# A two-layer gated cross-attention kernel: no warm-up of TensorE, both key halves begun together, FFN clips ahead of the LayerNorm factor

**Profiler page.** The page is one execution under the profiler, slowest core; times in us unless marked ns, Lnnn a source line. Parts: engine busy times, 40 slices in busy tenths (PEclk is TensorE's granted clock), DMA queues, the critical chain, the costliest instruction groups (busy, mean ns, idle before and its releaser), DMA issues.

```text
span 379.4 us, 5155 instructions; the slowest of 8 cores (376.9 to 379.4 us)
## 1 busy us (share of the span) xinstructions
PE 367.3 (97%) x1861; PEld 302.6 (80%) x1861; DVE 298.3 (79%) x450; ACT 249.9 (66%) x425; POOL 67.8 (18%) x50
## 2 busy tenths in 40 slices
PE   7899999999999999999999999999988999999995
PEld 6687777887778787878787878988967997887774
DVE  1658647649877798989898989796799979889785
ACT  2626523254684889798898795962573888898941
POOL 1003114000301010101181435831711000000000
PEclk9899999999999999999999999999999999999999
DMA  7992723367951995989997667875910995956001
GB/s 176 282 340 80 250 82 105 111 229 182 308 172 18 335 292 175 279 221 315 268 318 190 228 159 244 218 202 171 287 40 0 232 294 182 220 184 212 0 1 50
DMA packets 23082, 72.57 MB, mean 191 GB/s; under 512 B 2640, under 2 KB 4000, under 8 KB 23056
## 3 DMA queue, kind: packets, MB, share of 16 engines
q1 hardware_dynamic: 23056, 72.24, 63.8%
HBM read 71.77 MB, written 0.46 MB: 190 GB/s over the span
## 4 chain that ended last, share of the span: by engine, by line
PE 76%; DVE 10%; ACT 8%; DMA 2%; issue 1%; POOL 1%; SPq 0%; DVEq 0%; ACTq 0%
PE bank L675 16%; PE bank L676 16%; PE bank L677 16%; PE bank L855 5%; PE bank L686 4%; PE bank L682 4%; PE bank L683 4%; PE bank L875 3%; PE bank L872 2%; DVE w_lo L1121 2%; PE bank L873 2%; ACT probs L1068 2%; DMA c_raw<-ctxT 2%; ACT probs L1072 2%; DVE wf_lo_values L1139 1%
## 5 line engine op out<-in xcount | busy, mean ns | idle before, releaser
L1121 DVE TENSOR_TENSOR w_lo<-w_raw,w_hi 128x1024 fp32r<-128x1024 f32 (+3 forms) x128 | 140.0, 1128 | 22.0 <-ACT w_hi L1018 17.6
L1018 ACT ACTIVATE w_hi<-w_raw 128x1024 fp32r<-128x1024 f32 (+3 forms) x127 | 121.3, 989 | 27.6 <-DMA w_raw<-wq 9.7
L675 PE MATMUL bank<-w_hi,xT 128*112 128x512 f32 (+1 forms) x148 | 55.7, 376 | 0.0
L677 PE MATMUL bank<-w_hi,xT 128*112 128x512 f32 (+1 forms) x148 | 55.6, 376 | 0.0
L676 PE MATMUL bank<-w_lo,xT 128*112 128x512 f32 (+1 forms) x144 | 54.0, 375 | 0.0
L675 PE MATMUL bank<-w_hi,cT 128*125 128x512 f32 (+1 forms) x120 | 47.4, 395 | 2.7 <-DVE w_lo L1121 2.7
L676 PE MATMUL bank<-w_lo,cT 128*125 128x512 f32 (+1 forms) x120 | 46.7, 389 | 0.0
L677 PE MATMUL bank<-w_hi,cT 128*125 128x512 f32 (+1 forms) x120 | 46.5, 388 | 0.0
L1068 ACT ACTIVATE probs<-bank,nmax 112x487 f32<-112x487 f32 x48 | 31.4, 667 | 5.3 <-DVE nmax L1272 5.0
L665 POOL TENSOR_SCALAR probs<-probs,rinv 112x487 f32<-112x487 f32 x12 | 8.3, 689 | 129.5 <-DVE rinv L1277 129.5
L677 PEld LDWEIGHTS bank<-w_hi,xT 128*112 128x112 f32 x148 | 25.8, 174 | 5.8
(11 more groups left out here) (173 smaller groups left out, 690.2 us busy)
## 6 DMA issues: line engine op xcount, KB each, us to landing
w_raw<-wo SPq DMA_DIRECT2D x44, 512.0 KB, 6.9
w_raw<-wq SPq DMA_DIRECT2D x32, 512.0 KB, 7.0
w_raw<-wq SPq DMA_DIRECT2D x16, 384.0 KB, 6.9
w_raw<-wv SPq DMA_DIRECT2D x8, 512.0 KB, 5.9
w_raw<-wf SPq DMA_DIRECT2D x8, 512.0 KB, 5.9
w_raw<-wk SPq DMA_DIRECT2D x7, 512.0 KB, 11.6
w_raw<-wv SPq DMA_DIRECT2D x8, 384.0 KB, 4.7
wf_raw_values<-wf SPq DMA_DIRECT2D x5, 512.0 KB, 6.4
```

What stands on the lines that cost most here:

```text
L675: pe.matmul(out, stat[0], mov[0], start=start, stop=False)
L677: return pe.matmul(out, stat[1], mov[0], start=False, stop=stop)
L1018: act.activation(high_of(slab)[:, begun:], raw_of(slab)[:, begun:], ACT.Copy).then_inc(w_high, 1)
L1121: return dve.tensor_tensor(out, raw, f32(high), ALU.subtract)
```

**Old kernel.**

| what | value |
| --- | --- |
| median of 3 runs | 380.34 us (379.79 to 397.72) |
| the profiled execution | 381.31 us, span of its slowest core 379.4 us |
| PE busy | 367.3 us, 97% of the span |
| DVE busy | 298.3 us, 79% |
| ACT busy | 249.9 us, 66% |
| POOL busy | 67.8 us, 18% |
| HBM read | 71.77 MB, 190 GB/s over the span |
| the chain that ended last | PE 76%, DVE 10%, ACT 8%, DMA 2%, POOL 1% |

**Reference program.**

```python
x = x + tanh(g_xattn[0]) * L0_xattn(layernorm(x), ctx)   # 32 heads of 128, 8 KV heads, RMS norm of q and k
x = x + tanh(g_ffn[0])   * L0_ffn(layernorm(x))          # scaled and clipped as for FP8, 1024x1024
x = x + tanh(g_xattn[1]) * L1_xattn(layernorm(x), ctx)   # 16 heads of 96, 4 KV heads
x = x + tanh(g_ffn[1])   * L1_ffn(layernorm(x))          # 8 routed adapters of rank 16

def L0_xattn(latents, context):          # latents 112x1024, context 375x1024 for each core
    kv = concatenate([context, latents])
    q = rms_norm(latents @ Wq) * q_norm_w
    k = rms_norm(kv @ Wk) * k_norm_w
    v = kv @ Wv
    return softmax(q @ k.T / sqrt(128)) @ v @ Wo     # by groups of 4 query heads

def L0_ffn(x):
    x_scale = 448 / max(max(abs(x)), 1e-12)          # one maximum over all of x
    w_scale = 448 / max(max(abs(W)), 1e-12)
    return clip(x * x_scale, -448, 448) @ clip(W * w_scale, -448, 448) / (x_scale * w_scale)
```

**Patch.** The 12 warm-up products of TensorE on the identity at the start are gone. The keys of layer 0 begin with a new step, KF, for each of the first two context tiles: products for both halves c, before the next tile. The first half of the second half's slab (FIRST, 1) is therefore loaded and split early as well. After it the halves' slabs alternate, x is loaded ahead of the fourth pair of context tiles, and the latent products (KX) and transposes (KT) stand elsewhere among them. GpSimd's clips of FFN slabs 5 and 6 stand ahead of its LN, and no longer wait for x_spread. VectorE's clip of slab 7 moves from place 412 of the schedule to 399. The last output columns are cut 256, 512, 256 instead of 384, 384, 256. The tables HIGHS_AT and LOWS_AT are new as well (not shown).

```diff
--- before.py
+++ after.py
@@ -24,7 +24,7 @@
-WARM = 12
+WARM = 0
...
-UP_COLS = (slice(0, 384), slice(384, 768), slice(768, HID))
+UP_COLS = (slice(0, 256), slice(256, 768), slice(768, HID))
...
     L0, L1 = LAYERS
-    put("FIRST", 0)
-    put("CH", 0)
-    put("CH", 1)
+    for m in range(2):
+        put("FIRST", m)
+        put("CH", m)
     for i in range(1, PAIRS):
+        if i == PAIRS - 1:
+            put("LN", 0)
+            put("XN", 0)
         put("CH", 2 * i)
         put("CH", 2 * i + 1)
-    put("LN", 0)
-    put("XN", 0)
-    for c in range(CHUNKS):
-        for j in range(PAIRS):
-            multiply(("wk0", c, j), "KV", "k", c, j)
-            if (c, j) == (0, PAIRS - 1):
-                turn_x(0)
-            if (c, j) == (1, 0):
-                for i in range(PAIRS):
-                    multiply(("wk0", 0, i), "KX", 0, i)
-                put("KN", 0, CT)
-                put("KS", 0, CT)
-                multiply(("wk0", 1, 0), "KX", 1, 0)
-            if c == 1:
-                if j in (1, 2):
-                    for t in (2 * j - 2, 2 * j - 1):
-                        put("KT", 0, t)
-                        put("KH", 0, t)
-        tiles = KVT if c else CT
-        for t in range(tiles):
+    def normed_keys(c, tiles):
+        for t in tiles:
             put("KN", c, t)
             if t:
                 put("KS", c, t - 1)
-        put("KS", c, tiles - 1)
+        if tiles[-1] == (KVT if c else CT) - 1:
+            put("KS", c, tiles[-1])
+
+    def turned_keys(c, tiles):
+        for t in tiles:
+            put("KT", c, t)
+            put("KH", c, t)
+
+    for m in range(2):
+        multiply(("wk0", m, 0), "KF", m)
+    multiply(("wk0", 0, 1), "KV", "k", 0, 1)
+    multiply(("wk0", 1, 1), "KV", "k", 1, 1)
+    multiply(("wk0", 0, 2), "KV", "k", 0, 2)
+    turn_x(0)
+    multiply(("wk0", 0, 3), "KV", "k", 0, 3)
+    normed_keys(0, range(CT))
+    for i in range(PAIRS):
+        multiply(("wk0", 0, i), "KX", 0, i)
+    put("KN", 0, CT)
+    put("KS", 0, CT)
+    for i in range(2):
+        multiply(("wk0", 1, i), "KX", 1, i)
+    turned_keys(0, range(2))
+    multiply(("wk0", 1, 2), "KV", "k", 1, 2)
+    turned_keys(0, range(2, KVT))
+    multiply(("wk0", 1, 3), "KV", "k", 1, 3)
+    normed_keys(1, range(KVT))
     for j in range(PAIRS):
         multiply(("wv0", 0, j), "KV", "v", 0, j)
         tops(j)
...
@@ -257,10 +268,10 @@
     for h in range(2):
         output(L0, L0.groups - 1, h)
     final_output(L0, range(2, G))
+    put("WP", 5)
+    put("WP", 6)
     put("LN", 1)
     put("XN", 1)
-    for k in range(5, KS - 1):
-        put("WP", k)
     for j in range(PAIRS):
         if j == PAIRS - 1:
             turn_x(1)
...
-    412,
+    399,
...
@@ -594,19 +606,26 @@
                 sp.dma_start(c_raw[:, k, :], io["ctxT"][:, k, :]).then_inc(c_loaded[k], 16)
 
 
-            sp.dma_start(raw_of(ring[0])[:, 0:BANK], source(ring[0])[:, 0:BANK]).then_inc(first_loaded, 16)
-            load_context(0)
-            sp.dma_start(raw_of(ring[0])[:, BANK:SLAB], source(ring[0])[:, BANK:SLAB]).then_inc(loaded[0], 16)
-            load_context(1)
-            for i in range(1, PAIRS):
-                load(i)
-                load_context(2 * i)
-                load_context(2 * i + 1)
+            for m in range(2):
+                sp.dma_start(raw_of(ring[m])[:, 0:BANK], source(ring[m])[:, 0:BANK]).then_inc(first_loaded[m], 16)
+                load_context(m)
+            for m in range(2):
+                sp.dma_start(raw_of(ring[m])[:, BANK:SLAB], source(ring[m])[:, BANK:SLAB]).then_inc(loaded[m], 16)
+            load(2)
+            load_context(2)
+            load_context(3)
+            load(3)
+            load(4)
+            load_context(4)
+            load_context(5)
             sp.dma_start(x_sb[:], io["x"]).then_inc(x_loaded, 16)
+            load(5)
+            load_context(6)
+            load_context(7)
             sp.dma_start(small[:], io["small"]).then_inc(small_loaded, 16)
             dead = (("S", 0, 3, G - 1), scored, (0,)), (("PV", 0, 3), weighted, (3, 4)), (("S", 0, 5, G - 1), scored, (1,)), \
                 (("S", 0, 7, G - 1), scored, (2,)), (("PV", 0, 7), weighted, (5, 6, 7))
-            for n in range(PAIRS, len(ring)):
+            for n in range(PAIRS + 2, len(ring)):
                 for event, done, places in dead:
                     if n == due(event):
                         sp.wait_ge(done, at[event])
...
@@ -635,8 +654,6 @@
                     slab = ("wf", e[1])
                     if at[e] == 1:
                         pool.wait_ge(most_chain, 6)
-                    if e[1] == 5:
-                        pool.wait_ge(x_spread, 2)
                     wait_loaded(pool, slab)
                     pool.tensor_scalar(raw_of(slab), raw_of(slab), w_scl[:], LIMIT, ALU.mult, ALU.min).then_inc(w_clipped, 1)
                 elif e[0] == "LN":
@@ -736,21 +753,22 @@
                         if n == 3 and i == 1:
                             done.then_inc(x_turned, 1)
                     done.then_inc(x_turned, 1)
+                elif e[0] == "KF":
+
+                    m = e[1]
+                    for c in range(2):
+                        if m == 0:
+                            pe.wait_ge(first_low, c + 1)
+                        else:
+                            wait_split(pe, ("wk0", c, 0))
+                        if c == 0:
+                            pe.wait_ge(c_low, m + 1)
+                        for t in range(CT):
+                            done = product(KV_BANKS["k", c][t][0:CR, :], [tile(t, hl, m) for hl in range(2)], slab_tile(("wk0", c, 0), m, BANK), m == 0, False)
+                    done.then_inc(multiplied, 1)
                 elif e[0] == "KV":
                     kind, c, j = e[1:]
                     slab = (f"w{kind}0", c, j)
-                    if slab_no[slab] == 0:
-
-                        for m in range(2):
-                            if m == 0:
-                                pe.wait_ge(first_low, 1)
-                            else:
-                                wait_split(pe, slab)
-                            pe.wait_ge(c_low, m + 1)
-                            for t in range(CT):
-                                done = product(KV_BANKS[kind, c][t][0:CR, :], [tile(t, hl, m) for hl in range(2)], slab_tile(slab, m, BANK), m == 0, False)
-                        done.then_inc(multiplied, 1)
-                        continue
                     wait_split(pe, slab)
                     if (kind, c) == ("k", 0):
 
...
@@ -761,7 +779,7 @@
                                 done = product(KV_BANKS[kind, c][t][0:CR, :], [tile(t, hl, k) for hl in range(2)], slab_tile(slab, m, BANK), False, k == KS - 1)
                         done.then_inc(multiplied, 1)
                         continue
-                    tiles = range(CT) if (kind, c, j) == ("k", 1, 0) else range(2) if (kind, c) == ("v", 1) and j >= 2 else range(KVT)
+                    tiles = range(CT) if (kind, c, j) == ("k", 1, 1) else range(2) if (kind, c) == ("v", 1) and j >= 2 else range(KVT)
                     for t in tiles:
                         out = KV_BANKS[kind, c][t]
                         if j == 0 and (kind, c) == ("v", 0):
...
@@ -999,8 +1017,9 @@
                     act.wait_ge(c_loaded[i], 16)
                     act.activation(cT[:, 0, i, :], c_raw[:, i, :], ACT.Copy).then_inc(c_high, 1)
                 elif e[0] == "FIRST":
-                    act.wait_ge(first_loaded, 16)
-                    act.activation(high_of(slabs[0])[:, 0:BANK], raw_of(slabs[0])[:, 0:BANK], ACT.Copy).then_inc(first_high, 1)
+                    m = e[1]
+                    act.wait_ge(first_loaded[m], 16)
+                    act.activation(high_of(slabs[m])[:, 0:BANK], raw_of(slabs[m])[:, 0:BANK], ACT.Copy).then_inc(first_high, 1)
                 elif e[0] == "W":
 
                     slab = slabs[e[1]]
```

More of the change, by code:

```diff
@@ L354, in with_splits @@
     return queue + [(kind, n) for _, n, kind in left]
-SLAB_STEPS = ("KV", "KX", "VB", "Q", "WO", "WE", "P1", "FF", "FE", "CS", "LOW", "UP")
+SLAB_STEPS = ("KF", "KV", "KX", "VB", "Q", "WO", "WE", "P1", "FF", "FE", "CS", "LOW", "UP")
 def flamingo(nc, io):
@@ L455, in flamingo @@
     c_loaded = [sem(f"ctx_loaded{k}") for k in range(KS)]
-    first_loaded, first_high, first_low = sem("first_loaded"), sem("first_high"), sem("first_low")
+    first_loaded = [sem(f"first_loaded{m}") for m in range(2)]
+    first_high, first_low = sem("first_high"), sem("first_low")
     x_loaded, small_loaded, stored = sem("x_loaded"), sem("small_loaded"), sem("stored")
@@ L1016, in _ @@
                         continue
-                    begun = BANK if e[1] == 0 else 0
+                    begun = BANK if e[1] < 2 else 0
                     act.activation(high_of(slab)[:, begun:], raw_of(slab)[:, begun:], ACT.Copy).then_inc(w_high, 1)
@@ L1131, in _ @@
                 elif e[0] == "FIRST":
```

(5 more changed lines are left out.)

**Estimate beforehand.** TensorE was taken to set the time nearly everywhere (97% busy), with loads bounding the start. 380.3 - 2.3 (start) + 1.7 (FFN) - 0.1 (last columns) gave about 379.6 us, range 376.8 to 382.6.

**Outcome.** The edit hardly moved the run time (+0.3%).

The changed kernel takes 381.41 us (median of 18 runs, 380.01 to 422.0), the kernel before 380.35 us (18 runs, 379.05 to 397.72). The ratio is 1.003, with a 95% interval of 1.002 to 1.004: slower by about 1 us, and clear of the noise. I had forecast a gain of 0.8 us. (On both sides the highest run had one die at a lower clock; the ratios and the means over runs leave such runs out.)

What follows compares the result with a forecast made beforehand.

Steps and rivals of the forecast that it cites:

- The gap is filled: At the start, nine more key products fit into TensorE's 2.70 us wait for loads: 2.1 us gained.
- The low clock comes earlier and the loads hide much of it: At the start without warm-up, half clock comes from about 7 us, largely hidden by loads: 1.0 us gained.
- Waiting for the new split: At the start, TensorE waits for the newly early split of the keys' second half: some 0.8 us lost.
- At the FFN rstd stands behind the clips: Ahead of the FFN, clips of slabs 5 and 6 delay rstd from 265 to near 270 us: about 1.7 us lost.
- The last columns: At the end, output columns cut 256, 512, 256 finish a little sooner: 0.1 us gained.
- The other side: Strongest slower case: clock low until 15 us or longer, no start gain, late rstd costs 3 us: 383 us, within 2%.

**Why the prediction was wrong.**

The main cause of the measured outcome is the missing warm-up. TensorE had done nothing before its first product at 7.0 us, and on core 5 it ran its first 12 products at a distance of 0.43 us instead of 0.23 us: 12 x 0.2, about 2.4 us (6 to 13 products on the eight cores). That is as much as beginning both key halves together should have brought. With the 12 warm-up products alone put back into the changed kernel its ratio to the kernel before went from 1.003 to 0.9999; with them put back beside the old FFN order, from 1.0014 to 0.9971. So the warm-up is worth 1.2 to 1.5 us. The second cause is the FFN order, worth 0.6 to 1.1 us in the same four kernels. With both put back the kernel is 1.1 us faster than before, so what is left of the change is a gain.

The distance of 0.43 us is the one that core 5 of the kernel before had where its granted clock was recorded as 0.50, that is 1.2 GHz. The Trainium skill, "TensorE: Matmul & The Clock Gate", section "What's actually happening", says that an idle array is clocked at 1.2 GHz. The pace of the first products agrees with that, for 512 columns at 1.2 GHz are 0.427 us; the granted clock recorded for that stretch, 1.00, does not show it.

- *The gap is filled: 2.1 us gained.* The gap of 2.7 us ahead of the second set of key products did vanish, and products filled it. But 2.7 us was the gap of one core; over the eight it was 1.9 us on average, so that 2.1 us was a little too much.
- *The low clock comes earlier and the loads hide much of it: 1.0 us gained.* This is the step that failed. I had read a slow stretch at 12.5 us on the slowest core of the kernel before and credited the change with hiding it. Only two of eight cores had it. In the changed kernel all eight start at half pace, and little hides it: with the warm-up put back, 24 products ran in the time of 13, so the loads would have fed TensorE. The start gained 0.36 us on average, 1.0 us on the core that I had read, not 2.3 us.
- *Waiting for the new split: 0.8 us lost.* It did not occur: with TensorE at half pace there was no wait behind its first product. With the warm-up back, such waits came to 0.4, 0.7 and 1.3 us on three cores and to none on a fourth; the other four ran at a lower clock throughout.
- *At the FFN rstd stands behind the clips: 1.7 us lost.* The mechanism was right, the size was that of some cores. GpSimd's clip of slab 5 began between 256.9 and 261.0 us, as the slab landed, so rstd was done between 264.8 and 269.4 us; the FFN stage, 25.05 us before, took 24.2 to 27.2 us. On the two cores that waited longest the granted clock fell to half behind the wait, which the forecast had not counted. With this order alone in the kernel before, the time rose by 0.9 us (ratio 1.0024, 1.0008 to 1.0039).
- *The last columns: 0.1 us gained.* On core 5, from the first product of the last stage to the end of the last addition, it took 2.52 us against 2.40 us before. No gain.
- *Not in the sum at all.* From the keys to x the changed profile loses 0.8 us, and in layer 1's attention it gains 1.9 us. The new split places are the likeliest source of the gain, since the kernel before with the new FFN order, which has the old places, took 79.95 to 80.05 us there on seven cores (80.5 us on one) and the changed one 78.4 to 78.6 us on all. But with rstd put ahead of the clips, and the places as changed, it took 78.4 to 81.4 us. Neither stage was run by itself, and this stays open.
- *The other side.* The sentence on the slower outcome named the right thing, a low clock with nothing before the first products, but priced it at 383 us, because it added a late rstd of 3 us and left out the gain behind the FFN.

I also read one core. The average core is as fast as before (377.3 us); the time is that of the slowest of eight, and it moved from 378.7 to 379.4 us. An order that gains 0.2 us on half the cores and costs up to 1.5 us on three is a loss. The late rstd is not all of the spread: with the FFN part taken back, the slowest core still stood 2.4 us above the mean, against 1.8 us for the kernel before on the same chip.

**What to carry to other kernels.**

A few products on constants during the first loads are not idle work: if TensorE's first real products are not starved by loads, a cold start costs half of their pace for several microseconds (up to 5.4 us here). Look for it in the distance of matmul starts, not in the granted clock. Do not put an instruction whose inputs come by a late load ahead of a short one that a chain needs, on an in-order engine; check the landing on all cores, and price it on the slowest. Tables of places, which say where in the schedule each slab is split, are tuned to an order: undoing the FFN order alone (384.5 us) measured the mismatch and not the order.

**What the runs showed of the hardware.**

The recorded clock and the pace part ways at the start: 13 products in 5.4 us at a granted clock of 1.00, where 24 ran with a warm-up and the same 1.00, both on core 5 of one chip.

A wait of TensorE is sometimes followed by a low granted clock, and sometimes not. With rstd ahead of the clips, all cores waited 1.9 us for x between 286 and 290 us, in layer 1. These are cores 2 and 5 of that kernel:

```profile
288.00:290.00 2.00, 0.29 (x2) 0.00 (x0) 1.90 (x5) 0.00 (x0) 0.45 (x1) 1.00 0.00 0
292.00:294.00 2.00, 2.00 (x8) 1.93 (x7) 1.64 (x4) 0.96 (x2) 0.00 (x0) 0.50 0.00 0
...
292.00:294.00 2.00, 2.00 (x13) 1.90 (x12) 1.97 (x5) 1.46 (x3) 0.00 (x0) 1.00 0.00 0
```

8 products against 13 in 2 us, behind the same wait. Cores 1, 2 and 4 fell to 0.50 in this way, the other five stayed at 1.00. So a wait costs its length, and on some cores a further microsecond or two; what decides which cores was not found. The changed kernel had 2.0 cores in a run with a mean clock under 0.9965, the kernel before 0.7, the changed one with its warm-up 0.6 (seven runs only). The FFN order alone, in the kernel before with its warm-up, had 1.3 (ten runs). Why the warm-up at the start should lower that number was not tested.

VectorE's scaling of the second half of x (112x512) took 1.56 us beside a GpSimd clip instead of 0.48 us, and the second of GpSimd's two clips took 3.86 us instead of 3.70 us. The Trainium skill, "SBUF — State Buffer", section "Who interferes with whom", says that such a VectorE instruction can need the port pair it shares with GpSimd, and is then blocked for the whole of GpSimd's if that one was issued first. The trace agrees only in part. The 1.56 us end at 268.82 us, just behind the first of the two clips (264.84 to 268.54 us). But the same scaling of the first half of x took its usual 0.49 us from 266.40 us on, within that same clip, and the 1.22 us behind the slow one ended at 270.08 us, well inside the second clip.
